# Reordering the head of a fused Mamba, attention and MoE kernel: Tanh, the small weight turns, contexts 1 to 3, and the masks

**Trace summary.** One profiled execution on the slowest core, in us unless ns is written; L12 is line 12 of the kernel. 1 busy time (PEld: TensorE's weight loads), 2 busy tenths in 40 slices (PEclk: granted clock), 3 DMA queues, 4 the chain that ended last, 5 costly groups with the idle time before them and its releaser, 6 DMA issues. The chain is left out here.

```text
span 671.8 us, 10672 instructions
## 1 busy us (share of the span) xinstructions
PE 530.5 (79%) x2588; PEld 401.7 (60%) x2596; DVE 449.8 (67%) x1389; ACT 364.7 (54%) x992; POOL 282.8 (42%) x287
## 2 busy tenths in 40 slices
PE   4976687777999999999978989989730799999600
PEld 4432163445777787787866877877520688888500
DVE  3665977677878888776666474564260388888648
ACT  2788775644869667765545845655310355555300
POOL 1133544435666456543057036017027165555600
PEclk9786599988899999999999899999955799999955
DMA  7221666645523212102952029103193357897395
GB/s 243 67 66 36 171 190 201 183 160 160 162 95 95 82 38 96 69 2 66 310 162 68 1 82 364 64 8 111 43 272 112 104 169 241 270 298 232 104 367 195
DMA packets 88601, 96.72 MB, mean 144 GB/s; under 512 B 7234, under 2 KB 80602, under 8 KB 87530
## 3 DMA queue, kind: packets, MB, share of 16 engines
q1 hardware_dynamic: 77498, 75.66, 37.1%
q0 software_dynamic: 6144, 17.34, 7.1%
q10 hardware_dynamic: 4912, 3.17, 1.6%
HBM read 60.20 MB, written 35.78 MB: 143 GB/s over the span
## 5 line engine op out<-in xcount | busy, mean ns | idle before, releaser
L925 PE MATMUL ps<-big 128*128 128x256 f32 (+5 forms) x1792 | 440.6, 385 | 60.0 <-ACT big L827 23.8
L925 PEld LDWEIGHTS ps<-big 128*128 128x128 f32 (+2 forms) x1800 | 300.0, 183 | 155.5 <-ACT big L827 32.4
L577 POOL TENSOR_TENSOR big<-big 128x512 f32<-128x512 f32 x64 | 86.7, 1355 | 140.1 <-DVE big L1415 115.8
L612 POOL DMA_INDIRECT dispatched<-big x64 | 62.6, 979 | 80.2 <-DVE big L1605 45.0
L821 ACT ACTIVATE big<-big 128x256 f32<-128x256 f32 x128 | 57.9, 500 | 60.3 <-DVE big L1534 59.9
L636 POOL DMA_INDIRECT expert_out<-big x64 | 61.4, 959 | 55.9 <-issue 40.5
L1523 DVE CUSTOM_DVE_ANT_0 big<-ps,big 128x256 f32<-128x256 f32 x128 | 49.0, 420 | 49.8 <-PE ps L925 47.0
L810 ACT ACTIVATE big<-big 128x256 f32<-128x256 f32 x128 | 63.3, 499 | 1.9 <-DVE big L1523 1.7
L728 ACT ACTIVATE big<-big 128x255 f32<-128x255 f32 x128 | 56.9, 498 | 1.6 <-issue 0.8
L905 ACT ACTIVATE big<-ps 128x256 f32<-128x256 f32 x64 | 24.6, 384 | 49.1 <-PE ps L1267 48.8
L816 ACT ACTIVATE big<-ps 128x256 f32<-128x256 f32 x64 | 24.3, 379 | 41.5 <-PE ps L925 41.4
(11 more groups left out here) (198 smaller groups left out, 644.9 us busy)
## 6 DMA issues: line engine op xcount, KB each, us to landing
dispatched<-initrec SPq DMA_DIRECT2D x8, 1092.0 KB, 8.8
big<-dispatched SPq DMA_DIRECT2D x32, 273.0 KB
big<-state_rows SPq DMA_DIRECT2D x16, 512.0 KB, 5.4
expert_out<-zeros SPq DMA_DIRECT2D x8, 1024.0 KB, 7.6
big<-in_L_ffn_w_gate SPq DMA_DIRECT2D x32, 256.0 KB, 3.7
big<-in_L_ffn_w_up SPq DMA_DIRECT2D x32, 256.0 KB, 4.2
big<-in_L_ffn_w_down SPq DMA_DIRECT2D x32, 256.0 KB, 4.1
big<-expert_out SPq DMA_DIRECT2D x3, 2048.0 KB, 12.6
```

Of the source, the lines that this page charges most:

```text
L577: pool.tensor_tensor(place, hst[s % 2], c_row(s), ALU.mult).then_inc(prod_done, 1)
L612: pool.indirect_dma_start(xg_dram, bass.IndirectOffsetOnAxis(loc[:, (2 * b + h) % 4, i:i + 1], 0), rec[:, (2 * b + h) % 4, :], None).then_ ...
L925: mm = lambda o, a, b, s, e, **k: pe.matmul(o, a, b, start=s, stop=e, **k)
```

**Timings so far.**

| what | value |
|---|---|
| median of 3 runs | 673.81 us (671.57 to 674.06) |
| profiled execution | 673.57 us, span 671.8 us |
| busy: PE, DVE, ACT, POOL | 79%, 67%, 54%, 42% of the span |
| six small-weight turns on PE | 17.25 to 18.36 us |
| copies of contexts 1 to 3 on ACT | 17.36 to 18.23 us |
| masks on DVE | 20.07 to 22.47 us |
| table load ahead of batch 0's Exp on ACT | at 23.98 us, 1.28 us |
| copy of `inT`'s second half on ACT, the last that the convolution waits for | 10.38 to 10.97 us |
| last turn of the projection weights on PE | ends at 7.01 us |
| 60 to 95 us | DVE busy 31.32 of 35 us, granted PE clock 0.62 |

**Computes.**

```python
# layer 0 mixer (B=4, L=256, 128 context channels, 256 inner, 16 states)
x = einsum('bld,ed->bel', ctx, in_proj_w)
x = silu(causal_conv4(x, conv_w) + conv_b)
dt_low, Bm, Cm = split(einsum('bdl,ed->bel', x, x_proj_w), [8, 24])
dt = softplus(einsum('brl,dr->bdl', dt_low, dt_proj_w) + dt_proj_b)
state = state * exp(dt * A) + (dt * x) * B      # scan over the 256 positions
y = (einsum(state, C) + D * x) * silu(layernorm(residual))
# then, each gated by tanh(g): a ternary-weight MLP, cross attention of 16 heads
# over the context (masked), and a mixture of 64 experts with top 8
```

**Modification.** Four pieces move; none of their arithmetic changes. (1) ScalarE's wait for the six vector loads and its Tanh no longer stand first: the wait stands ahead of the first Silu, the Tanh behind the projection's copies. A load of the Exp table is written behind batch 0's Silu. (2) TensorE turns the small weights ahead of the first convolution, and VectorE copies them out ahead of the layer norm's statistics. (3) ScalarE copies contexts 1 to 3 behind batch 0's Silu. (4) VectorE's `masks()` stands in slot 16.

```diff
@@ ScalarE
-            act.wait_ge(ld_vec, 96)
-            act.activation(tg[:, :], gates[:, :], ACT.Tanh).then_inc(tanh_done, 1)
             act.preload_act_table(ACT.Silu)
             act.wait_ge(ctxT_ps, 1)
             act.activation(ctxT[:, 0, NTAP - 1:], bank(0)[:, 0:L], ACT.Copy).then_inc(ctxT_sb, 1)
             act.wait_ge(inT_ps, 2)
             act.activation(inT[:, 1].rearrange("p j c -> p (j c)"), bank(2), ACT.Copy).then_inc(inT_sb, 1)
-            act.wait_ge(ctxT_ps, 3)
-            act.activation(ctxT[:, 1, NTAP - 1:], bank(5)[:, 0:L], ACT.Copy).then_inc(ctxT_sb, 1)
-            act.activation(ctxT[:, 2:4, NTAP - 1:], v2(bank(4), 2), ACT.Copy).then_inc(ctxT_sb, 1)
...
+            act.wait_ge(ld_vec, 96)
             conv_silu(0)
+            act.preload_act_table(ACT.Exp)
+            act.wait_ge(ctxT_ps, 3)
+            act.activation(ctxT[:, 1, NTAP - 1:], bank(5)[:, 0:L], ACT.Copy).then_inc(ctxT_sb, 1)
+            act.activation(ctxT[:, 2:4, NTAP - 1:], v2(bank(4), 2), ACT.Copy).then_inc(ctxT_sb, 1)
             xdbl_evac(0)
+            act.activation(tg[:, :], gates[:, :], ACT.Tanh).then_inc(tanh_done, 1)
             middle(0)
@@ TensorE, ahead of conv(0, e); taken away from behind the turns of contexts 1 to 3
+            pe.wait_ge(ld_small, 16 * 3)
+            for e in range(ND):
+                pe.transpose(bank(3)[:, e * NPROJ:(e + 1) * NPROJ], xp_n[0:NPROJ, e * P:(e + 1) * P],
+                             ident[0:NPROJ, 0:NPROJ])
+                pe.transpose(bank(3)[0:RANK, 128 + e * P:128 + (e + 1) * P], dtp_n[:, e], ident[:, :])
+                ins = pe.transpose(bank(3)[:, 384 + e * NE:384 + (e + 1) * NE], gate_n[0:NE, e * P:(e + 1) * P],
+                                   ident[0:NE, 0:NE])
+            ins.then_inc(smallT_ps, 1)
@@ VectorE, ahead of the wait for ld_x; taken away from behind the statistics
+            dve.wait_ge(smallT_ps, 1)
+            dve.tensor_copy(flat(xpT), bank(3)[:, 0:ND * NPROJ])
+            dve.tensor_copy(dtpT[0:RANK, :], bank(3)[0:RANK, 128:384])
+            dve.tensor_copy(flat(gateT[:, :, :]), bank(3)[:, 384:384 + ND * NE]).then_inc(smallT_sb, 1)
@@ VectorE, ahead of first_rest(0)
-            masks()
@@ VectorE, slots
+                elif k == 16:
+                    masks()
```

More of the change, by code:

```diff
@@ L959, in _ @@
             ins.then_inc(ctxT_ps, 1)
[L960 to L967, removed]
             def project(g):
@@ L1327, in _ @@
             ins.then_inc(ln1_stats, 1)
[L1328 to L1331, removed]
             dve.wait_ge(ld_vec, 96)
```

**After the run.** Run time went down by 0.77%.

| | before | changed |
|---|---|---|
| median, first comparison (6 runs each) | 673.44 us | 668.09 us (667.21 to 670.34) |
| ratio | | 0.9923 (0.9898 to 0.9948) |
| profiled execution | 673.57 us, span 671.8 | 667.76 us, span 666.0 |
| median, the same program measured again beside the later runs | 674.47 us (10) | 667.34 us (5), ratio 0.9904 (0.9876 to 0.9933) |

The change makes the kernel faster by 5.4 us in the first comparison and 7.1 us in the second: 0.8% to 1.0%.

What follows compares the result with a forecast made beforehand. The prediction took TensorE's 16.27 us block to bound the scan: 3.0 + 1.9 - 0.9 = about 3.9 us, so 673.8 - 3.9 = 669.9, and 669.6 us with a shorter slow-clock stretch; range 666.0 to 672.8.

Steps and rivals of the forecast that it cites:

- 0.3 for the clock: In TensorE's 16.27 us block: a shorter slow-clock stretch could add a little, taking the forecast from 669.9 to 669.6 us.
- The convolution starts 3.0 us earlier: In the head: with Tanh gone from ScalarE's front, the convolution starts at about 8.1 us instead of 11.11.
- The context copies leave 1.9 us between convolution and Silu free, and 0.9 is given back behind it: Batch 0's Silu ends 1.9 us earlier; table load and context copies before the projection's copy give back 0.9.
- TensorE's block moves 3.9 us, and only that counts, while the 6 us of ScalarE and VectorE do not: Ahead of the scan: VectorE waits for TensorE's 16.27 us block at 37.29, so only the block's 3.9 us earlier start counts.
- ScalarE and VectorE come about 6 us earlier to the scan without the masks (2.4 us) and the load (1.28): In the head: without masks and Exp table load, both engines reach the scan about 6 us earlier, but wait for TensorE.
- The masks vanish in slot 16: In slot 16: the masks fall right ahead of a 3.30 us wait for TensorE and should vanish in it.
- The rest passes the gain on almost whole: Behind the head: later stages are tied to the scan by semaphores, so the head's gain reaches the end almost whole.
- The way to the other side: In the 16.27 us block: a longer lower clock costs about 3.4 us, masks hold up the scan 2.4, giving about 675.7.

**Why the prediction came out, and the step in it that missed.**

The prediction was 669.6 us (666.0 to 672.8), a gain of 3.9 us in the head that everything behind it passes on. Measured: 668.09 us, 5.4 us under the kernel before, and 7.1 us under it in a second comparison. The main cause is that batch 0's way from the loads to the first scan step became 6.7 to 7.9 us shorter (first scan at 32.36 us before, at 24.42 and 25.65 in two profiles of the changed kernel). By the rows of the two profiles this is 2.9 and 3.0 us from the earlier start of the convolution, 1.8 and 0.4 from its faster pace, 1.1 from the context copies behind the Silu, 1.4 from the masks and 0.8 from the Exp table load, net of a wait for TensorE that shows in its place. The range held, but in part by luck: the head gave more than the 4.2 us forecast for the whole (3.9 and 0.3 for the clock), by way of a term that the forecast had put at almost nothing, and the first comparison came out nearer to it than the second.

- *The convolution starts 3.0 us earlier.* Right: 2.87 and 3.03 us. With the Tanh and its wait back in front, the changed kernel took 670.42 us and its first scan started 3.3 to 4.6 us later.
- *The context copies leave 1.9 us between convolution and Silu free, and 0.9 is given back behind it.* Right: 1.8 and 0.7 us.
- *TensorE's block moves 3.9 us, and only that counts, while the 6 us of ScalarE and VectorE do not.* This is the step that missed. It gave 0.3 us to a shorter stretch at the lower clock in the block and nothing to the convolution, and carried over the block's 16.27 us and the convolution's 5.56 us. They took 12.93 and 3.72 us in one profile and 14.62 and 5.12 in the next: over the block the granted clock was 0.79 before and 1.00 and 0.88 behind the change. So the block ended 9.1 and 6.2 us earlier (at 28.25 and 31.18 instead of 37.36), and what the prediction had written off came due. It also took VectorE's wait of 1.66 us at 37.29 for the one that ends last. Before the change, ScalarE went into the other batches' Silu at 35.52 us without a wait for the block, and the fifth scan step, at 43.74, waited 1.21 us for ScalarE. The block had an estimated 0.25 us to spare: the Silu's second half, due at 36.57, needs what the block has done 1.04 us ahead of its end (30.14 against 31.18 in the second profile of the changed kernel).
- *ScalarE and VectorE come about 6 us earlier to the scan without the masks (2.4 us) and the load (1.28).* The size holds at a fixed clock, 3.9 + 1.4 + 0.8, but the two pieces are worth 1.4 and 0.8 and not the 3.7 of their durations, as the masks began at 20.07 us while ScalarE still copied the projection until 20.94, and a longer wait of 0.5 us for TensorE showed in the load's place.
- *What came due* are the masks and the Exp table load, on ScalarE's and VectorE's chain. With the masks put back in the head, the kernel took 669.86 us and the first scan was 2.3 us later (the slower convolution of that run taken off; more than 1.4, as there they also wait for the Tanh), though the block ended 5.1 us earlier than before. With the Exp load and the context copies put back, it was 2.9 us later, 1.28 of it the load, and the kernel took 670.53 us beside 667.34; there the block also ended 2.55 us later, so this total is not the load's and the copies' alone. With the Tanh alone moved, the block started 3.35 us earlier but the first scan 1.45 only, because the masks wait for the Tanh; the kernel took 671.81 us, ratio 0.9981 (0.9950 to 1.0013). The pieces need each other: of the early start's 3.35 us, 1.9 were lost where the masks stayed.
- *The masks vanish in slot 16.* Right: the wait behind them fell from 3.30 to 0.28 us and the lead stayed at 7.8 us. They took 3.2 us there and not 2.4, so it was closer than forecast.
- *The rest passes the gain on almost whole.* The order of the work does: in the second profile the lead was 6.3 us at the fifth scan step and 7.5 at the final sums. In the first it fell from 7.1 to 4.3 us between 310 and 400 us, where the granted clock was 0.89 and 0.77 in two 15 us stretches (1.00 and 0.89 in the kernel before and in the second profile, which lost nothing there), and it ended at 5.8.
- *The way to the other side,* a longer spell of the lower clock in the block, went the other way: in no profile was the block longer than 16.27 us.

What stays open is how much of the block's shorter time belongs to the change. In all four profiles with contexts 1 to 3 copied ahead of the Silu (the kernel before, alone, with the Tanh moved, and with 16 turns added; the changed kernel with the copies put back) the block took 16.27 us; in all four with them copied behind it 12.93 or 14.62. The two groups differ in one more figure: from the end of the convolution to the start of the block TensorE took 4.3 to 4.6 us in the first four and 3.36 us in each of the others. That is a pattern in eight executions, not a mechanism shown, and no run changed that stretch alone. The convolution's own gain is not a steady one: it took 3.72, 5.12, 6.09 and 5.09 us in four profiles whose TensorE work up to it is the same, and 5.56 and 5.47 without the small turns ahead of it. With 16 extra turns in TensorE's idle stretch, the kernel before had it at 3.69 us, in one profile, and took 672.88 us, ratio 0.9981 (0.9952 to 1.0011). The small weight turns were not undone alone, so their share is only read, and apart from what they may do to the clock it is small or none. They stand between 6.8 and 8.3 us, where TensorE was idle before, and there they hold the convolution: it starts at 8.08 to 8.24 us, and at 7.67 with the Tanh alone moved. Their copies ended 0.2 us behind the Silu before the change (19.15 against 18.96), so of the 0.85 us that the projection waited for them only that much was theirs.

**What to carry to other kernels.**

Where two chains run within a microsecond of each other, both have to be moved: price each piece on its own chain, and check which pieces wait for one another (the masks for the Tanh) before taking one alone. Do not carry a TensorE block's length over a reordering if its rows show the lower granted clock; give it a range from its length at either level. And an earlier start at the head of a kernel tied by semaphores reaches the end, but one profile of it can show two or three microseconds more or less by where the clock falls (2.8 us of lead lost in one of two here).

**What the runs showed of the hardware.**

- An unchanged program had its convolution at 3.72 and 5.12 us in two executions, and a program alike up to there at 6.09. The Trainium skill, "TensorE: Matmul & The Clock Gate", section "What's actually happening", calls the point at which the clock rises variable from run to run, since what watches the activity does not restart with the kernel. That it varies agrees; the plus or minus 500 ns that the section gives is less than the 1.4 us between the two executions.
- Where it stood on ScalarE's chain, a switch of its table cost its row and nothing more: 1.28 us, with the load at 20.15 us and the Exp behind it at 21.44 (the changed kernel with that load put back). The Trainium skill, "ScalarE: Activation LUTs", section "What ACT_TABLE_LOAD costs", gives about 1.28 us for the load and about 1.38 us for a drain. The first figure agrees; the drain shows nowhere in the head, where the instruction behind a load starts within 0.03 us of the load's end unless it waits for VectorE or for a transfer.
- The Tanh of four columns needed no table load of its own behind the Silu's table (at 17.50 us with the Tanh alone moved), nor behind the Exp's (15.07 us in the changed kernel). The kernel before had paid for one at 4.40 us and for the Silu's at 8.80.
